# One of three weight sums per quad moved from VectorE to an adding SBUF-to-SBUF DMA, quad 12's weights split by columns, and some orders exchanged

## What was changed

In quads 2 to 11 and 14 to 23, blocks 4 and 5 are no longer written by VectorE. A third load writes blocks 0 and 3 there from HBM too, and an adding transfer within SBUF adds block 2 to both. Quad 12's weights are loaded and summed in two halves by columns, gate first. In the attention part M1 goes before M3 in groups 1 to 7, and the x2 sums, the last slab sums, the statistics of tile 11 and the x sums change places.

```diff
-GRP_ORDER = ("M5", "N2", "M3", "M1", "Q4", "M7", "N6")
+GRP_ORDER = ("M5", "N2", "M1", "M3", "Q4", "M7", "N6")
+GRP_ORDER0 = ("M5", "N2", "M3", "M1", "Q4", "M7", "N6")
+DMA_SUM = tuple(j for j in range(2 * NQ) if j % NQ > 1)
...
         def wgu_load(j):
...
+            if j == NQ:
+                wh = w[:, 0:4096].rearrange("p (s u f) -> p s u f", u=2, f=512)
+                src = wgu_d[0].rearrange("p (s u f) -> p s u f", u=2, f=512)
+                e.dma_start(out=wh[:, :, 0], in_=src[:, :, 0]).then_inc(s_wgh, 16)
+                e.dma_start(out=wh[:, :, 1], in_=src[:, :, 1]).then_inc(s_wgu[0], 16)
+                return
...
+            if j in DMA_SUM:
+                e.dma_start(out=w[:, 4096:6144].rearrange("p (s f) -> p s f", f=1024),
+                            in_=wgu_d[j % NQ].rearrange("p (s f) -> p s f", f=1024)[:, 0:4:3]).then_inc(s_wgd[j % 2], 16)
+
+        def wgu_accumulate(j):
+            w = wslot[j % 2].rearrange("p (s f) -> p s f", f=1024)
+            n = dma_sum_count(j)
+            e.wait_ge(s_wgu[j % 2], 32 * (j // 2 + 1) - (16 if j % 2 == 0 and j > NQ else 0))
+            e.wait_ge(s_wgd[j % 2], 16 * n)
+            e.dma_start(out=w[:, 4:6], in_=w[:, 2:3].to_broadcast([128, 2, 1024]),
+                        accum_op=ALU.add).then_inc(s_wga[j % 2], 16)
...
                 rstd_pool(NT + 7)
+            if j in DMA_SUM:
+                wgu_accumulate(j)
...
-            e.wait_ge(s_wf, 3 * j + 2)
+            if j == NQ:
+                e.wait_ge(s_wfh, 2)
+            else:
+                e.wait_ge(s_wf, w_sum_count(j) - 1)
+                if j in DMA_SUM:
+                    e.wait_ge(s_wga[j % 2], 16 * dma_sum_count(j))
...
+        def w_sum_half(i, u):
+            w = wslot[0].rearrange("p (s u f) -> p s u f", u=2, f=512)[:, :, u]
...
-        x2_sum(0)
-        for i in range(2):
-            slab_sum(6, i)
+        x2_sum(1)
+        x2_sum(2)
         qv_product(14)
         slab_difference(0)
-        x2_sum(1)
-        x2_sum(2)
         qv_product(15)
         group_pre(0)
...
-        for i in range(2):
-            slab_sum(7, i)
...
+            if c in (2, 3):
+                slab_sum(4 + c, 0)
+                slab_sum(4 + c, 1)
             group_final(c, 0)
...
         y1_add(11)
+        stats(11, s_y1)
+        y1_add(12)
         x_sum(0, 0)
-        y1_add(12)
...
         y1_add(14)
-        stats(11, s_y1)
         y1_add(15)
...
                 if pair == 3:
-                    for i in range(3):
-                        w_sum(NQ, i)
+                    for i in range(2):
+                        w_sum_half(i, 0)
+                    for i in range(2):
+                        w_sum_half(i, 1)
+                    w_sum_half(2, 0)
+                    w_sum_half(2, 1)
```

More of the change, by code:

```diff
@@ L45, in _wout_bank @@
     return (4 if t <= 7 else (0, 6, 2, 4, 6, 0, 2, 4)[t - 8]) + n
-GRP_ORDER = ("M5", "N2", "M3", "M1", "Q4", "M7", "N6")
+GRP_ORDER = ("M5", "N2", "M1", "M3", "Q4", "M7", "N6")
+GRP_ORDER0 = ("M5", "N2", "M3", "M1", "Q4", "M7", "N6")
 GRP_AB = (6, 2, 0)
 GRP_CD = (0, 6, 2)
-X2_ORDER = ("M3", "Q4", "M1", "M7", "N6")
+X2_ORDER = ("Q4", "M3", "M1", "M7", "N6")
 def _grp_done(c, name):
-    return 7 * c + GRP_ORDER.index(name) + 1
+    return 7 * c + (GRP_ORDER if c else GRP_ORDER0).index(name) + 1
 def _grp_bank(c, which):
@@ L86, in _ln, with w_sum_count, dma_sum_count @@
     return L if L < NT else NT + L % 2
+def w_sum_count(j):
+    return 3 * (j + 1) - len([i for i in DMA_SUM if i <= j])
+def dma_sum_count(j):
+    return len([i for i in DMA_SUM if i % 2 == j % 2 and i <= j])
 def _gu_done(j, name):
@@ L157, in _build_nc @@
     pr = at16("t_p", o_t + 8192, 2 * 1024)
-    x2t = [at16(f"t_x2t{i}", o_x1T + (8192, 12288, 0)[i], 2048).rearrange("p (k t) -> p k t", t=TG) for i in range(3)]
+    x2t = [at16(f"t_x2t{i}", o_x1T + (0, 12288, 8192)[i], 2048).rearrange("p (k t) -> p k t", t=TG) for i in range(3)]
     w6 = [at16(f"t_w6{i}", o_x1T + 4096 + 1024 * i, 512) for i in range(2)]
@@ L275, in _build_nc @@
     s_wgu = [S(f"wgu{i}") for i in range(2)]
+    s_wgd = [S(f"wgu_second_copy{i}") for i in range(2)]
+    s_wga = [S(f"w_sum_by_dma{i}") for i in range(2)]
+    s_wgh = S("wgu_gate_half")
+    s_wfh = S("w_sum_gate_half")
     s_wf = S("w_sum")
@@ L527, in group @@
                 wout_half(c - 1, 1)
-            e.wait_ge(s_x2, 1)
             e.wait_ge(s_g5, c + 1)
-            group_product(c, "M3")
-            e.wait_ge(s_x2, 3)
+            if c == 0:
+                e.wait_ge(s_x2, 2)
+                group_product(c, "M3")
+                e.wait_ge(s_x2, 3)
             e.wait_ge(s_w6, c + 1)
@@ L534, in group @@
             group_product(c, "M1")
+            if c > 0:
+                group_product(c, "M3")
             group_product(c, "Q4")
@@ L721, in quad @@
                 e.wait_ge(s_cp, 4 * j)
+            if j == NQ:
+                e.wait_ge(s_wf, w_sum_count(NQ) - 1)
             product(j, "M5u")
@@ L727, in quad @@
             e.wait_ge(s_w, 2 * j + 1)
-            e.wait_ge(s_wf, 3 * j + 3)
+            if j == NQ:
+                e.wait_ge(s_wfh, 3)
+            e.wait_ge(s_wf, w_sum_count(j))
             if q == 0:
@@ L1075, in x2_sum @@
         def x2_sum(i):
-            e.wait_ge(s_hev, 2 * NT)
+            e.wait_ge(s_hev, 2 * (12 if i == 0 else NT))
             if i >= 3:
                 e.wait_ge(s_x2, i)
-            out, a, b = ((x2t[1], x2_block(0, 1), x2_block(1, 1)), (x2t[2], x2_block(1, 0), x2_block(0, 0)),
+            out, a, b = ((x2t[2], x2_block(1, 0), x2_block(0, 0)), (x2t[1], x2_block(0, 1), x2_block(1, 1)),
                          (x2t[0], x2_block(0, 0), x2_block(1, 1)), (x2_block(1, 0), x2_block(1, 0), x2_block(1, 1)),
@@ L1146, in y_norm @@
             normalise(NT + t, ybt(NT + t), 0, D, s_yn)
+        def w_sum_half(i, u):
+            w = wslot[0].rearrange("p (s u f) -> p s u f", u=2, f=512)[:, :, u]
+            done, n = ((s_wfh, 0), (s_wf, w_sum_count(NQ - 1)))[u]
+            if i == 0:
+                if u == 0:
+                    e.wait_ge(s_wgh, 16)
+                else:
+                    e.wait_ge(s_wgu[0], 32 * (NQ // 2) + 16)
+                e.tensor_tensor(out=w[:, 4:6], in0=w[:, 0:4:3], in1=w[:, 2:3].to_broadcast([128, 2, 512]),
+                                op=ALU.add).then_inc(done, 1)
+            elif i == 1:
+                e.wait_ge(done, n + 1)
+                e.tensor_tensor(out=w[:, 0:4:3], in0=w[:, 0:4:3], in1=w[:, 1:2].to_broadcast([128, 2, 512]),
+                                op=ALU.add).then_inc(done, 1)
+            else:
+                e.wait_ge(s_dn, 7 * 3 + 6)
+                e.tensor_tensor(out=w[:, 6], in0=w[:, 1], in1=w[:, 2], op=ALU.subtract).then_inc(done, 1)
         def w_sum(j, i):
@@ L1150, in w_sum @@
             if i == 0:
-                e.wait_ge(s_wgu[j % 2], 32 * (j // 2 + 1))
-                if j in (NQ, NQ + 1):
-                    e.wait_ge(s_dn, 7 * 3 + (4, 7)[j - NQ])
+                e.wait_ge(s_wgu[j % 2], 32 * (j // 2 + 1) - (16 if j % 2 == 0 and j > NQ else 0))
+                if j == NQ + 1:
+                    e.wait_ge(s_dn, 7 * 3 + 7)
                 if j >= 2:
                     e.wait_ge(s_gu, _gu_done(j - 2, "N6u"))
+                if j in DMA_SUM:
+                    return
                 e.tensor_tensor(out=w[:, 4:6], in0=w[:, 0:4:3], in1=w[:, 2:3].to_broadcast([128, 2, 1024]),
@@ L1158, in w_sum @@
             elif i == 1:
-                e.wait_ge(s_wf, 3 * j + 1)
+                if j not in DMA_SUM:
+                    e.wait_ge(s_wf, w_sum_count(j) - 2)
                 e.tensor_tensor(out=w[:, 0:4:3], in0=w[:, 0:4:3], in1=w[:, 1:2].to_broadcast([128, 2, 1024]),
@@ L1162, in w_sum @@
             else:
-                if j == NQ:
-                    e.wait_ge(s_dn, 7 * 3 + 6)
                 e.tensor_tensor(out=w[:, 6], in0=w[:, 1], in1=w[:, 2], op=ALU.subtract).then_inc(s_wf, 1)
@@ L1346, in vector_prog @@
                     cast(2 * c + 2 + i)
+                if c == 6 and i == 1:
+                    x2_sum(0)
                 qv_product(2 * c + i)
```

## What the kernel has to compute

```python
x = layernorm(x + attn(x))        # attn: q and v projections, 3-level Haar transform along the
                                  # tokens, products, inverse transform, output projection
def ffn(x):                       # DIM 1024, HIDDEN 3072, int8-valued weights / 127
    gate = einsum('bsd,hd->bsh', x, wg)
    up = einsum('bsd,hd->bsh', x, wu)
    h = silu(gate) * up
    return einsum('bsh,dh->bsd', h, wd)
x = layernorm(x + ffn(x))         # x: 2 x 8192 x 1024, float32
```

## Baseline

| | before |
|---|---|
| median of 3 runs | 633.96 us |
| the profiled execution's own time | 633.94 us |
| its span, slowest core | 632.4 us |
| TensorE matmul busy | 612.3 us, 97% |
| VectorE busy | 501.5 us, 79% |
| GpSimd busy | 86.7 us, 14% |
| granted TensorE clock, by core | 0.997 to 0.999 |

### Profiler output for the unedited kernel

How to read it: one execution, slowest core, us unless ns; L and a number is a source line. 1 busy time by engine, 2 the same in 40 slices (tenths; PEclk the granted TensorE clock), 3 DMA queues, 4 the chain that set the end, 5 groups by cost and what they waited for, 6 DMA issues and landing times.

```text
span 632.4 us, 10506 instructions; the slowest of 8 cores (629.8 to 632.4 us)
## 1 busy us (share of the span) xinstructions
PE 612.3 (97%) x2916; PEld 283.2 (45%) x2973; DVE 501.5 (79%) x796; ACT 298.4 (47%) x632; POOL 86.7 (14%) x131
## 2 busy tenths in 40 slices
PE   6999999999999999999999999999999999999995
PEld 3655534444444444444444444444444444444443
DVE  2368787677977889889999997888887777899954
ACT  2535537666874554555553111255455555521212
POOL 2651000400001111011001101221100100011101
PEclk9999999999999999999999999999999999999999
DMA  8999994491512933113107031413321221001211
GB/s 186 223 236 232 157 157 81 107 160 68 101 33 113 366 133 122 67 67 132 69 1 134 0 135 51 149 67 135 122 78 68 97 103 68 1 1 45 89 68 66
DMA packets 35241, 67.82 MB, mean 107 GB/s; under 512 B 19184, under 2 KB 19184, under 8 KB 34672
## 3 DMA queue, kind: packets, MB, share of 16 engines
q0 software_dynamic: 13248, 46.14, 29.1%
q1 hardware_dynamic: 21648, 20.98, 11.2%
q10 hardware_dynamic: 288, 0.03, 0.0%
HBM read 45.12 MB, written 8.39 MB: 85 GB/s over the span
## 4 chain that ended last, share of the span: by engine, by line
PE 90%; DMA 4%; DVE 3%; issue 2%; SPq 0%; ACT 0%; DVEq 0%; POOL 0%; ACTq 0%; POOLq 0%
PE pb L642 45%; PE pb L649 21%; PE pb L544 8%; PE pb L509 7%; PE pb L479 6%; DMA t_xr<-xn 3%; PE pb L499 1%; PE pb L465 1%; DMA t_w<-wgu 1%; DVE t_x2t L1082 0%; SPq L323 0%; DVE t_xr L1307 0%; DVE t_bst L1123 0%; DVE t_w L1160 0%; DVE t_w L1156 0%
## 5 line engine op out<-in xcount | busy, mean ns | idle before, releaser
L642 PE MATMUL pb<-t_x1T,t_w 128*128 128x512 bf16 x750 | 172.9, 379 | 1.7 <-DVE t_w L1160 0.7
L642 PEld LDWEIGHTS pb<-t_x1T,t_w 128*128 128x128 bf16 x768 | 74.8, 98 | 92.1 <-issue 3.0
L649 PE MATMUL pb<-t_wd,t_h 128*128 128x512 bf16 x376 | 84.9, 379 | 0.4
L928 ACT ACTIVATE t_sg<-pb 128x512 f32<-128x512 f32 x96 | 57.1, 595 | 29.5 <-DVE pb L1288 29.5
L642 PE MATMUL pb<-t_tx,t_w 128*128 128x512 bf16 x283 | 65.5, 379 | 1.6 <-DVE pb L1281 1.1
L642 PE MATMUL pb<-t_x1n,t_w 128*128 128x512 bf16 x283 | 65.6, 379 | 0.3
L649 PE MATMUL pb<-t_tf,t_hs 128*128 128x512 bf16 (+1 forms) x296 | 64.9, 370 | 0.3
L649 PEld LDWEIGHTS pb<-t_wd,t_h 128*128 128x128 bf16 x384 | 37.5, 98 | 45.3
L544 PE MATMUL pb<-t_wo,t_mix 128*128 128x512 bf16 x251 | 56.3, 379 | 0.3
L380 POOL DMA_DIRECT2D t_w<-wgu x24 | 13.5, 561 | 266.7 <-PE pb L642 173.7
L479 PE MATMUL pb<-t_xh,t_slab 128*128 128x512 bf16 x201 | 45.3, 379 | 0.4
(11 more groups left out here) (120 smaller groups left out, 841.7 us busy)
## 6 DMA issues: line engine op xcount, KB each, us to landing
t_w<-wgu POOLq DMA_DIRECT2D x24, 768.0 KB, 4.0
t_xr<-xn SPq DMA_DIRECT2D x16, 512.0 KB, 14.4
t_xr<-bout POOLq DMA_DIRECT2D x16, 512.0 KB, 46.4
y<-t_yb SPq DMA_DIRECT2D x15, 512.0 KB, 2.7
t_w<-wgu POOLq DMA_DIRECT2D x24, 256.0 KB, 3.0
t_wd<-wd POOLq DMA_DIRECT2D x4, 1536.0 KB, 8.8
t_slab<-wq POOLq DMA_DIRECT2D x8, 256.0 KB, 14.0
t_slab<-wv POOLq DMA_DIRECT2D x8, 256.0 KB, 16.4
```

The costliest lines, as they stand in the source:

```text
L642: mm = e.matmul(pb[bank], w[:, 128 * kk:128 * (kk + 1)], x[:, kk, :], start=(opens and kk == 0), stop=(kk == 3), skip_group_check=True)
L649: mm = e.matmul(out, left[:, c], right[:, c], start=(opens and c == 0), stop=(c == NK - 1), skip_group_check=True)
L928: e.activation(out=sg[i], in_=pb[bank], func=AF.Silu, bias=0.0, scale=S_DEQ).then_inc(s_silu, 1)
```

## Measured

Change in run time: +1.1%.

The changed kernel takes 641.47 us (median of 4 runs) against 634.15 us before: ratio 1.011, 95% interval 1.0096 to 1.0124. It is 7.3 us slower, by 1.1%. One run of each kernel (712.71 and 662.49 us) was slow at a lower granted clock on some cores and is left out of the ratio.

The account below looks back on a forecast made before the run. The prediction took TensorE to bound the kernel: 634.0 us, less 2.5 us for the new orders, plus 5.5 us for late adding transfers in quads 2 and 3, gives 637 us, range 630.5 to 650.

Parts of the forecast that it names:

- orders and halves of quad 12: First group, quad 0 and ahead of quad 12: new orders and half loads gain 2.5 of 3.1 us of TensorE waits.
- quads 2 and 3 in the queue of the down weights: Quads 2 and 3: adding transfers stand behind 3 MB of down weights in the same queue; about 5 to 6 us lost.
- in most quads it fits: Most quads: addition lands about 12 us after the first issue, quad starts 13.8 us after; fits with little slack.
- TensorE is the limit, and the sums taken off VectorE gain nothing: Where the change acts: matmuls fill 97% of the span, so the 20 sums leaving VectorE were hidden and give nothing.
- Quad 2's wait costs its own length: Quad 2: addition lands at 215.5 us, start wanted at 212.7 us; only this delay counted, no lower clock.
- The rival of the prediction by which every quad waits 1 us: All 20 quads: bf16 additions take twice as long as float32, 1 us wait each, 655 us; slower by over 2% 0.13.

## Review

### Why the prediction was right in direction and too small in size

The prediction was 637 us, a loss of 3 us; measured are 641.47 us, a loss of 7.3 us. The main cause of the slowdown is that the adding transfers of quads 2 and 3 share one DMA queue with the 6.3 MB of down weights. With the sums of these two quads back on VectorE the kernel took 632.3 us, against 638.4 us with them as adding transfers (in both runs quad 14's adding transfer was issued ahead of an rstd, the reciprocal standard deviation of a tile, instead of behind it). With quad 2's transfer issued ahead of its down weights instead of behind them, quad 2's wait of 3.5 to 5.6 us was gone and the wait of quad 3 grew from at most 0.7 to 10 or 11 us.

By differences between runs, each good to about 1.5 to 2 us, the loss is made up of four terms:

| term | predicted, us | by the runs, us |
|---|---|---|
| orders and halves of quad 12 | -2.5 | -4.7 to -4.9 |
| quads 2 and 3 in the queue of the down weights | +5.5 | +6.1 |
| quad 14 behind the rstd | 0 | +3.1 |
| the other adding transfers | 0 | +2.7 |

So the step that failed is "in most quads it fits", which put the other 18 transfers at nothing. They cost 5.8 us. The gain of the orders, 2.3 us larger than counted, hid part of that.

- **TensorE is the limit, and the sums taken off VectorE gain nothing.** Right. With all sums on VectorE and the rest of the change kept, TensorE waited for no sum on any core, and the kernel took 629.6 us, the fastest of all.

- **The orders and the halves of quad 12 gain 2.5 us.** The mechanism was right, the size too small: with all sums on VectorE they gain 4.7 to 4.9 us (ratio 0.9926 of 634.5 us; 629.64 against 634.53 us). On core 5, 2.7 us come in the groups, 1.2 us in quads 0 to 11, 0.9 us in the down products. The prediction counted the wait of 1.3 us in the groups alone. The steps from group to group also became shorter, from 9.67 to 9.50 us for all but the first, and these gaps are too short to stand in the list of waits.

- **The adding transfers of quads 2 and 3 queue behind the down weights; quad 2 loses 2.8 us, both together 5 to 6 us.** The mechanism was right and the sum near the 6.1 us by the runs, but its parts were not. On the slowest core the delay was 7.9 us: 5.58 us of wait, 1.8 us of lower clock and 0.50 us of wait at quad 3. Two readings were too kind. The prediction let the loads run at 428 GB/s from 0.6 us after the first issue and had the queue empty 31 us after quad 2's first load (198.9 to 230 us). Measured are 33.3 us (194.08 to 227.35 us): the engines were busy for only 0.21 of the time until 196 us, and quad 2's own loads went at 245 GB/s from 198 to 200 us, where the down weights reached 430 GB/s. And it had quad 2 start 13.8 us after its first load, where TensorE wanted to start 13.3 us after it (212.92 less 5.58 less 194.08 us). The Trainium skill's page "DMA: Bandwidth & Descriptors", section "Two DMAs through the same engine are not ordered", says that descriptors of one queue of one engine start in order. By that rule a transfer behind 3.1 MB waits for them to start, and these traces agree: 10 us from issue to landing against a median of 5.1 us.

- **Quad 2's wait costs its own length.** A miss inside that term, but a small one. Idle for 3.5 to 5.6 us, TensorE came back at the lower of its two clock levels (1.2 instead of 2.4 GHz), and 16 matmuls took 4.9 to 5.6 us instead of 3.6 us. With matmuls put into the wait the clock stayed up and the kernel took 640.6 us (ratio 1.0094, interval 1.0057 to 1.013, against 1.011, interval 1.0096 to 1.0124). These intervals overlap; the trace of core 5 shows the 16 matmuls back at 3.61 us and quad 3 starting only 0.3 us earlier, as it waits for its own transfer. The page "TensorE: Matmul & The Clock Gate" of the Trainium skill, section "What's actually happening", calls the half rate the default that activity releases. The trace agrees: 0.71 was granted over the window after the idle time, and 1.00 in the next.

- **In most quads the addition lands about 12 us after the first issue, the quad starts 13.8 us after, and it fits.** This is the step that failed. The durations were right: a landing of 5.1 us was measured, 4.9 us estimated. What failed is that GpSimd was taken as free to issue. Quad 14's transfer stood behind an rstd that waited for VectorE, went out 3 us late, and TensorE waited 2.3 to 2.9 us, with 1.4 to 1.7 us of lower clock behind it on five of the eight cores. This is a loss that the prediction did not see at all. Moved ahead of the rstd it took the kernel from 641.5 to 638.4 us.

- **And the slack was thinner than said.** With quads 2 and 3 summed by VectorE and quad 14's transfer ahead of the rstd, single quads still waited 0.2 to 3.0 us, 1.0 to 6.1 us in all per core, which leaves 632.3 instead of 629.6 us. In part the store of an output tile ran over the same DMA engines: the transfers of quad 14 on two cores landed after 8.4 to 8.5 us, those of quad 15 on the other six after 6.3 to 6.6 us. No run moved the stores, so their share is not shown, and why single quads of the first half are hit on one core and not on another was not settled. The rival of the prediction by which every quad waits 1 us did not come about (its 655 us are the 637 us and 1 us for each of 18 quads). Its ground, bf16 additions that take twice as long as float32 ones of the same bytes, did not hold either: about 181 GB/s at full share against 149 (156 GB/s at 1.05).

The sum on core 5, by its stages: -2.7 (groups) + 7.4 (quads 0 to 11: +8.5 by the transfers, -1.2 by the orders) - 0.9 (down products) + 4.5 (quad 14) = +8.3 us, and 0.8 us come from a later start of the groups (78.84 against 78.07 us). That is near the 9.5 us by which its span grew, 630.8 to 640.3 us; the median over runs of the slowest core grew by 7.3 us.

### What to carry to other kernels

Moving work from an engine that is not the limit to the DMA queue gained nothing here and made a hidden chain longer: load, wait on GpSimd, issue, addition, landing. Before doing it, write down for each use how much is in the same queue ahead of it and which instructions stand ahead of it on the issuing engine, and which other transfers use the same DMA engines then; the average quad says little, the two or three with neighbours decide. A backlog that is moved earlier must also be drained before the next deadline, and a gain in front of a second deadline in the same queue is given back there.

### What the runs showed of the hardware

- An adding transfer within SBUF occupies the DMA engines 1.6 to 2.1 times as long per byte as a plain load. In the run with quad 2's transfer ahead of the down weights, core 0 shows the quad's own loads, then a window that holds the adding transfer almost alone, then down weights (length, PE busy, clock, DMA share, GB/s):

```profile
198.00:200.00 2.00, 2.00 (x11) 1.00 1.19 349
200.00:206.00 6.00, 6.00 (x30) 1.00 0.47 85
...
212.00:218.00 6.00, 6.00 (x30) 1.00 1.08 411
```

  At full share that is 293 GB/s for loads whose rows are as short as those of the addition, 181 GB/s for the adding transfer, and 381 GB/s for the down weights with their longer rows. The Trainium skill's page "Collectives: The Full Stack", section "The bandwidth ceiling: the fold count and why AG ≠ RS ≠ AR", gives two source reads for each addition. These rates agree in direction; against loads of the same rows the addition takes 1.6 times, not twice, as long.
- Issuing it keeps GpSimd busy for 1.24 us, a plain load of the same bytes for 0.71 us.
- Idle times of TensorE of 0.2 to 2.2 us in front of a quad left the granted clock at 1.00 in the traces, those of 3.5 us and more were followed by the lower clock every time. Of those of 2.3 to 3.0 us some were and some were not: at quad 14 five cores of the changed kernel took 5.0 to 5.3 us for the next 16 matmuls and three took 3.61 us.
